# Cross-attention with layer norm in fp32: the mean of the centred weights by a GpSimd sum in place of a matmul, and a reordered start

## The chip, the cores and the metric

One Trainium2 chip, one of its cores. The metric is the device time of one execution in microseconds; the kernel before took 467.0 us (median of 3 runs, 466.4 to 467.17).

## The reference

Gated cross-attention for a batch of 16: `x` is 16 x 100 x 512, the context 16 x 361 x 512, 16 heads of 32, all in float32. Cut to what is computed:

```python
a = layer_norm(ctx, gamma, beta)
Q = (x @ Wq.T).reshape(B, T, 16, 32).transpose(0, 2, 1, 3)
K = (a @ Wk.T).reshape(B, S, 16, 32).transpose(0, 2, 1, 3)
V = (a @ Wv.T).reshape(B, S, 16, 32).transpose(0, 2, 1, 3)
scores = einsum("bhtd,bhsd->bhts", Q, K) * 32 ** -0.5
attn = softmax(where(mask, scores, -inf), axis=-1)
out = einsum("bhts,bhsd->bhtd", attn, V).transpose(0, 2, 1, 3).reshape(B, T, 512) @ Wo.T
return x + tanh(gate) * out
```

## The kernel before, in words

**Products in split form.** A float32 product is made of three matmuls of a rounded type: each operand is the sum of a high part (the value rounded) and a low part (the rest), and high x high, high x low and low x high are added in PSUM (`split_product`, lines 374 to 376). So each operand needs one rounding copy and one subtraction before PE can use it.

**Layer norm in the weights.** The mean of the context over its 512 features is taken out of the K and V weights instead of the context: each weight matrix, scaled by gamma, is centred over its input features (`centre`, line 1061). The mean needs a sum over 512 rows, which lie in four chunks of 128 partitions.

**Stages.** All engines run lists of instructions written out by hand and meet at semaphores. The prelude, which the change touches, is:
- PE warms up with `WARM_UP` = 9 matmuls of ones, each two passes in the trace (line 380).
- First queries (`first_queries`, lines 410 to 425): the first quarter of x (400 columns) by Wq, chunk by chunk of 128 features as they land. Per chunk 4 passes high x high (line 416), 4 with the low weights (419) and 4 with the low x (422).
- Three more quarters of queries, i = 1 to 3, lines 432 to 443: 12 passes per chunk, 4 chunks, results in the banks `ps_w` and `ps_av`, which ACT copies out (`keep_q`, line 717) before the next quarter writes them.
- Between these matmuls stand the weights' sums. `weight_sums` (line 385) sums K's weights behind chunk 1 of quarter 1, and V's behind chunk 1 of quarter 2: the row 32k + 1 of the bank receives the mean's share of chunk k, and the row 32k the share of a bias. ACT copies the bank to SBUF (`keep_part`, line 722). `weight_mean` (line 401) then adds the four rows and spreads the sum over all partitions, by a matmul with a matrix of zeros and ones (`pick_mean`); K's stands behind quarter 1, V's behind chunk 1 of quarter 3.
- VectorE centres a chunk of the weights, reading that mean from PSUM; ACT rounds it (`split_centred_hi`, line 726), VectorE takes the low part (`split_centred_lo`, line 1067). K's four chunks go between the splits of x and the statistics of the first contexts (`layer_norm_stats`, lines 984 and 989); V's come behind the low parts of the first context (`keep_first_nT_lo`, line 1132).
- The first K projection (`k_projection(0, g)`, lines 474 to 478) follows quarter 3 on PE, then the first V projection and the loop over batches.

**Queues around the change.** SP issues all loads: per chunk a piece of Wq (line 297) and one of x (298), then the mask, gamma, beta, the second quarter of x, the K weights, the gate, the third quarter of x (line 249, which waits until VectorE has split the first quarter), contexts and the fourth quarter, the V weights (312). ACT rounds Wq and x of the first quarter (lines 704, 710) and x of the others (710); VectorE subtracts (1050, 1052). GpSimd (POOL) has done nothing by then but build an identity matrix and one small reduction, which brings in its library of code (line 964); in the loop it takes a maximum over all partitions, 64 times (line 973).

The waits that the steps turn on:

```python
def weight_mean(i):                     # PE
    pe.wait_ge(part_kept, i + 1)
def centre(i, k):                       # VectorE
    if k == 0:
        dve.wait_ge(mean_in_psum, i + 1)
def k_projection(b, g):                 # PE
    elif g == G - 1:
        pe.wait_ge(centred, 2 * DC)
def load_xT(i):                         # SP
    if i >= 2:
        sp.wait_ge(xT_lo, DC * (i - 1))
```

Of the kernel before, what the change touches and what calls it, by code (L numbers as in the profile page):

```python
# [16 lines left out]
NEWTON_STEPS = 3  # L17
WARM_UP = 9

# [8 lines left out]
def xattn_program(nc, xT, ctx, ctxT, maskT_in, wqT, wkT, wvT, woT, gamma, beta, gate, outT):  # L28
# [27 lines left out]
    with ExitStack() as stack:  # L56
# [72 lines left out]
        w_centred = maxima_flat[:, 0:2 * D].rearrange("p (k n) -> p k n", k=2)  # L129
        pick_mean = maxima_flat[:, 2 * D:2 * D + P]  # L130

        bg_cols = maxima_flat[:, 2 * D + P:2 * D + 2 * P].rearrange("p (k n) -> p k n", k=DC)
        maskT = recip_bc[:, P:P + SC * B].rearrange("p (c b) -> p c b", c=SC)
        key_count = recip_bc[:, P + SC * B:P + (SC + 1) * B]
        w_part = x_all[:].rearrange("p (i n) -> p i n", i=2)
        x_rows = x_all[:, 0:2 * QCOLS].rearrange("p (i n) -> p i n", i=2)
        k_bias, v_bias = kv_bias[:, 0], kv_bias[:, 1]
# [7 lines left out]
        part_bank = [ps_s[:, 0], ps_s[:, 2]]  # L145
        mean_bank = [ps_s[:, 1], ps_s[:, 3]]

# [40 lines left out]
        wq_hi, wq_lo = sem("wq_hi"), sem("wq_lo")  # L188
        part_in_psum, part_kept, mean_in_psum = sem("part_in_psum"), sem("part_kept"), sem("mean_in_psum")
        centred, w_hi, w_lo = sem("centred"), sem("w_hi"), sem("w_lo")  # L190
# [38 lines left out]
        def _(sp):  # L229
# [66 lines left out]
            for k in range(DC):  # L296
                sp.dma_start(wq_raw[:, k], wqT[k * P:(k + 1) * P]).then_inc(wq_in[k], 16)
                sp.dma_start(xT_raw[0][:, k], xT[k * P:(k + 1) * P, 0:QCOLS]).then_inc(xT_first[k], 16)
            sp.dma_start(mask_u8[:, 0:SC - 1], maskT_in[0:(SC - 1) * P].rearrange("(c p) b -> p c b", p=P)
                         ).then_inc(mask_in, 16)  # L300
# [71 lines left out]
        def _(pe):  # L372
# [23 lines left out]

            def weight_mean(i):
                pe.wait_ge(part_kept, i + 1)
                if i == 0:
                    pe.wait_ge(picks_ready, 1)  # L400
                nc.tensor.matmul(mean_bank[i], pick_mean, w_part[:, i], start=True, stop=True
                                 ).then_inc(mean_in_psum, 1)

            def std_transpose(i, bank):
# [5 lines left out]
            def first_queries(k):  # L410

                dst = [q_banks[0][g][:, 0:QCOLS] for g in range(G)]
                wh, wl = ([w[:, k, g * P:(g + 1) * P] for g in range(G)] for w in (wqh, wql))
                pe.wait_ge(xT_hi, k + 1)
                for g in range(G):
                    nc.tensor.matmul(dst[g], wh[g], nTh[:, k], start=k == 0, stop=False)  # L416
                pe.wait_ge(wq_lo, k + 1)
                for g in range(G):
                    nc.tensor.matmul(dst[g], wl[g], nTh[:, k], start=False, stop=False)
                pe.wait_ge(xT_lo, k + 1)  # L420
                for g in range(G):
                    last = nc.tensor.matmul(dst[g], wh[g], nTl[:, k], start=False, stop=k == DC - 1)
                    if k == DC - 1 and g < G - 1:
                        last.then_inc(q_in_psum, 1)
                return last

            for i in range(QN):
                for k in range(DC):
# [15 lines left out]
                    if i == 0 and k == 3:  # L444
                        pe.wait_ge(maskT_kept, 1)
                        nc.tensor.matmul(count_bank[:, 0:SC * B], ones[:], maskT.rearrange("p c b -> p (c b)"),
                                         start=True, stop=True).then_inc(count_in_psum, 1)
                    elif i == 1 and k == 1:
                        weight_sums(0)
                    elif i == 1 and k == 3:  # L450
                        weight_mean(0)
                    elif i == 2 and k == 1:
                        weight_sums(1)
                    elif i == QN - 1 and k == 1:
                        weight_mean(1)

            def k_projection(b, g):
                if b == 0:

                    if g == 0:  # L460
                        pe.wait_ge(w_lo, DC)
                    elif g == G - 1:
                        pe.wait_ge(centred, 2 * DC)
                elif g == 0:

                    pe.wait_ge(k_kept, G * b - 1)
                    if b >= QB + 2:
                        pe.wait_ge(out_ready, b - QB - 1)
                elif g == 1:
                    pe.wait_ge(k_kept, G * b)  # L470
                else:
                    pe.wait_ge(k_kept, G * b + g - 1)
# [227 lines left out]
        def _(act):  # L700
            def split_xT(i, k):
                if i == 0:
                    act.wait_ge(wq_in[k], 16)
                    nc.scalar.copy(wqh[:, k], wq_raw[:, k]).then_inc(wq_hi, 1)
                    act.wait_ge(xT_first[k], 16)
                elif k == 0:
                    act.wait_ge(xT_in[i % 2], 16 * ((i + 1) // 2))
                if i >= 1:
                    act.wait_ge(xT_used, DC * (i - 1) + k + 1)
                nc.scalar.copy(nTh[:, k], xT_raw[i % 2][:, k]).then_inc(xT_hi, 1)  # L710
# [9 lines left out]
            def keep_part(i):  # L720
                act.wait_ge(part_in_psum, i + 1)
                nc.scalar.copy(w_part[:, i], part_bank[i]).then_inc(part_kept, 1)

            def split_centred_hi(i, k):
# [98 lines left out]
            for k in range(DC):  # L823
                split_xT(0, k)
            for i in range(1, QN):
                split_xT(i, 0)
                if i == QN - 1:
                    split_centred_hi(0, 0)
                    split_centred_hi(0, 1)
                split_xT(i, 1)  # L830
                if i == QN - 1:
                    keep_part(1)
                    split_centred_hi(0, 2)
                    split_centred_hi(0, 3)
                split_xT(i, 2)
                for g in range(G - 1):
# [3 lines left out]
                if i == 1:  # L840
                    act.wait_ge(gate_in, 16)
                    nc.scalar.activation(gate_sb[:, 1:2], gate_sb[:, 0:1], ACT.Tanh).then_inc(gate_ready, 1)
                    keep_part(0)
            for k in range(DC):
                keep_first_nT_hi(k)
# [108 lines left out]
        def _(pool):  # L954
# [10 lines left out]
                                           ).then_inc(library_ready, 1)  # L965
            pool.wait_ge(library_ready, 1)
            for b in range(B):
                for g in range(G):
# [9 lines left out]
        def _(dve):  # L978
# [65 lines left out]
            nc.vector.memset(bg_cols, 0.0)  # L1044
            nc.vector.memset(pick_mean, 0.0).then_inc(setup, 1)

            def split_xT_lo(i, k):
                if i == 0:
                    dve.wait_ge(wq_hi, k + 1)
                    nc.vector.tensor_tensor(wql[:, k], wq_raw[:, k], wqh[:, k], ALU.subtract).then_inc(wq_lo, 1)  # L1050
                dve.wait_ge(xT_hi, DC * i + k + 1)
                nc.vector.tensor_tensor(nTl[:, k], xT_raw[i % 2][:, k], nTh[:, k],
                                        ALU.subtract).then_inc(xT_lo, 1)

            def centre(i, k):

                if k == 0:
                    dve.wait_ge(mean_in_psum, i + 1)
                if DC * i + k >= 2:
                    dve.wait_ge(w_lo, DC * i + k - 1)  # L1060
                nc.vector.scalar_tensor_tensor(w_centred[:, k % 2], (wk_raw, wv_raw)[i][:, k],
                                               gamma_sb[:, k:k + 1], mean_bank[i], ALU.mult, ALU.subtract
                                               ).then_inc(centred, 1)
# [8 lines left out]
            for j in range(HG):  # L1072
                quadrant = HEAD_DIM * j
                nc.vector.memset(pick_mean[quadrant:quadrant + 2], 1.0)
            for g in range(G):
# [3 lines left out]
            for j in range(HG):  # L1079
                op = nc.vector.memset(pick_mean[HEAD_DIM * j:HEAD_DIM * j + 1], 0.0)  # L1080
            op.then_inc(picks_ready, 1)
            split_xT_lo(0, 0)
            split_xT_lo(0, 1)
            split_xT_lo(0, 2)
            split_xT_lo(0, 3)
            dve.wait_ge(mask_in, 32)
# [21 lines left out]
            split_xT_lo(2, 0)  # L1108
            split_xT_lo(2, 1)
            layer_norm_stats(0)  # L1110
            split_xT_lo(2, 2)
            split_xT_lo(2, 3)
            centre(0, 0)
            centre(0, 1)
            split_centred_lo(0, 0)
            split_xT_lo(3, 0)
            centre(0, 2)
            split_centred_lo(0, 1)
            centre(0, 3)
            split_centred_lo(0, 2)  # L1120
            split_xT_lo(3, 1)
            split_centred_lo(0, 3)
            layer_norm_stats(1)
            split_xT_lo(3, 2)
# [287 lines left out]
```

## Time and profile before

| what | before |
|---|---|
| median of 3 runs | 467.0 us |
| the profiled execution | 466.89 us |
| its span, first to last instruction | 465.1 us |
| PE busy | 458.1 us (98%) |
| VectorE (DVE) busy | 374.3 us (80%) |
| ScalarE (ACT) busy | 333.7 us (72%) |
| GpSimd (POOL) busy | 116.8 us (25%) |
| DMA | 45.12 MB, mean 97 GB/s |

Busy time is counted from an instruction's start to its modelled end; matmuls overlap, so a busy PE is not PE at its peak. The profiled execution takes 1.8 us more than its span. Times in timelines count from the start of the span. PE is TensorE's matmuls, SPq the queue from which SP issues its DMAs.

### The profile page before, as it was taken

What the parts mean: (1) busy time and instruction counts of PE and PEld (TensorE: products, weight loads), DVE (VectorE), ACT (ScalarE), POOL (GpSimd) and SP (SyncE); (2) the same over time, 40 slices, a digit from 0 to 9 for tenths busy, and PEclk for the clock granted to TensorE, in tenths of its full rate; (3) what the DMA queues carried; (4) which work ended last, traced back from release to release, by engine and by line L of the source; (5) the groups of instructions that cost most, each with busy time, mean ns of one, the idle gap of its engine ahead of it and who ended that gap; (6) DMA issues with size and microseconds to landing.
All of it is one profiled execution on the core that took longest, in us unless ns stands there. A gap on an engine that the chain in (4) does not pass through costs nothing.

```text
span 465.1 us, 13013 instructions
## 1 busy us (share of the span) xinstructions
PE 458.1 (98%) x5487; PEld 396.6 (85%) x5487; DVE 374.3 (80%) x646; ACT 333.7 (72%) x573; POOL 116.8 (25%) x71
## 2 busy tenths in 40 slices
PE   9999999899999999999999999999999999999997
PEld 9989978688888888888888888888888888889876
DVE  6387979797998799897869787877978597889872
ACT  4463659979788879787968779787576586759650
POOL 0000015042424222232323141212323231425600
PEclk9999999999999999999999999999999999999999
DMA  8987441432223230605142321212122123101101
GB/s 242 316 253 251 128 129 49 145 87 79 91 70 116 76 111 8 197 3 160 42 137 67 120 84 52 89 52 89 35 67 71 42 69 126 53 20 42 38 1 72
DMA packets 31906, 45.12 MB, mean 97 GB/s; under 512 B 5768, under 2 KB 24024, under 8 KB 31848
## 3 DMA queue, kind: packets, MB, share of 16 engines
q1 hardware_dynamic: 31848, 44.29, 30.5%
q8 instruction: 43, 0.70, 0.6%
q14 instruction: 15, 0.12, 0.1%
HBM read 40.24 MB, written 4.02 MB: 95 GB/s over the span
## 4 chain that ended last, share of the span: by engine, by line
PE 87%; DVE 8%; ACT 2%; issue 1%; POOL 1%; DVEq 0%; POOLq 0%; ACTq 0%
PE ps_w L374 21%; PE ps_w L375 19%; PE ps_w L376 19%; PE ps_s L519 10%; PE ps_av L539 6%; PE ps_av L552 2%; DVE probs L1160 2%; DVE maxima L1151 1%; DVE maxima L1155 1%; PE ps_s L374 1%; PE ps_s L375 1%; PE ps_s L376 1%; PE ps_s L380 1%; DVE q_sb L1160 1%; PE ps_s L416 1%
## 5 line engine op out<-in xcount | busy, mean ns | idle before, releaser
L973 POOL PARTITION_ALL_REDUCE maxima<-maxima x64 | 115.7, 1808 | 303.9 <-DVE maxima L1155 303.9
L765 ACT ACTIVATE probs<-ps_s,key_all 128x400 f32<-128x400 f32 x180 | 110.1, 681 | 38.5 <-PE ps_s L519 38.4
L1160 DVE TENSOR_TENSOR probs<-probs,maxima 128x1200 f32<-128x1200 f32 x60 | 83.5, 1392 | 2.3 <-POOL maxima L973 2.3
L772 ACT ACTIVATE probs<-probs 128x1200 f32<-128x1200 f32 x60 | 72.3, 1205 | 16.8 <-DVE probs L1160 16.5
L519 PEld LDWEIGHTS ps_s<-q_sb,kT 32*128 32x128 f32 (+1 forms) x1536 | 46.1, 179 | 15.0 <-issue 14.3
L519 PE MATMUL ps_s<-q_sb,kT 32*128 32x100 f32 (+1 forms) x1536 | 56.9, 277 | 0.0
L1151 DVE TENSOR_TENSOR maxima<-probs 128x400 f32<-128x400 f32 x60 | 35.3, 588 | 24.3 <-ACT probs L765 23.9
L756 ACT ACTIVATE v_all<-ps_w,key_all 128x512 f32<-128x512 f32 (+1 forms) x47 | 31.9, 680 | 25.6 <-PE ps_w L376 25.6
L374 PE MATMUL ps_w<-wqh,wkh 128*128 128x362 f32 x128 | 43.6, 341 | 0.0
L376 PE MATMUL ps_w<-wqh,wkl 128*128 128x362 f32 x128 | 42.3, 331 | 0.0
L375 PE MATMUL ps_w<-wql,wkh 128*128 128x362 f32 x128 | 41.7, 325 | 0.0
L1155 DVE TENSOR_TENSOR maxima<-maxima,probs 128x400 f32<-128x400 f32 x60 | 34.5, 575 | 6.2
L374 PE MATMUL ps_w<-wvh,nTh 128*128 128x512 f32 (+1 forms) x96 | 39.1, 408 | 0.0
L374 PE MATMUL ps_w<-nTh,wkh 128*128 128x362 f32 x112 | 38.2, 342 | 0.0
L375 PE MATMUL ps_w<-wvl,nTh 128*128 128x512 f32 (+1 forms) x96 | 38.1, 396 | 0.0
L376 PE MATMUL ps_w<-wvh,nTl 128*128 128x512 f32 (+1 forms) x96 | 37.8, 394 | 0.0
L374 PE MATMUL ps_w<-wvh,wqh 128*128 128x512 f32 (+1 forms) x92 | 37.7, 410 | 0.1
L375 PE MATMUL ps_w<-nTl,wkh 128*128 128x362 f32 x112 | 36.8, 329 | 0.0
L376 PE MATMUL ps_w<-nTh,wkl 128*128 128x362 f32 x112 | 36.5, 326 | 0.0
L375 PE MATMUL ps_w<-wvl,wqh 128*128 128x512 f32 (+1 forms) x92 | 36.1, 393 | 0.0
L376 PE MATMUL ps_w<-wvh,wql 128*128 128x512 f32 (+1 forms) x92 | 36.1, 392 | 0.0
L1168 DVE TENSOR_TENSOR prob_sums<-probs 128x400 f32<-128x400 f32 x56 | 33.5, 597 | 1.1 <-ACT probs L772 1.1
(176 smaller groups left out, 947.7 us busy)
## 6 DMA issues: line engine op xcount, KB each, us to landing
cT<-in_ctxT SPq DMA_DIRECT2D x32, 361.0 KB, 3.3
ctx_sb<-in_ctx SPq DMA_DIRECT2D x16, 512.0 KB, 3.9
ctx_sb<-in_ctx SPq DMA_DIRECT2D x16, 210.0 KB, 4.4
std_bc<-std_scratch SPq DMA_DIRECT2D x16, 180.5 KB, 3.3
recip_bc<-recip_scratch SPq DMA_DIRECT2D x56, 50.0 KB, 1.9
v_all<-in_xT SPq DMA_DIRECT2D x3, 800.0 KB, 7.3
x_all<-in_xT SPq DMA_DIRECT2D x12, 200.0 KB, 3.3
out_columns_dram<-x_all SPq DMA_DIRECT2D x12, 200.0 KB, 2.6
```

The costliest lines, as they stand in the source:

```text
L374: nc.tensor.matmul(dst, wh, mh, start=start, stop=False)
L375: nc.tensor.matmul(dst, wh, ml, start=False, stop=False)
L376: return nc.tensor.matmul(dst, wl, mh, start=False, stop=stop)
L519: last = nc.tensor.matmul(ps_s[0:rows[c], j, c * T:(c + 1) * T], kT[at, b % 2, g, c * P:c * P + rows[c]], q_sb[at, g, b * T:(b + 1) * T], ...
L756: nc.scalar.activation(v_sb[0:rows[c], b % 2, c], v_bank(b, c)[0:rows[c]], ACT.Identity, scale=key_all[0:rows[c], b, 1, c:c + 1]).then_inc ...
L765: nc.scalar.activation(probs_of(b)[:, g, c].rearrange("p (j t) -> p j t", j=HG), ps_s[:, :, c * T:(c + 1) * T], ACT.Identity, bias=key_all ...
L772: nc.scalar.activation(probs_of(b)[:, g], probs_of(b)[:, g], ACT.Exp, scale=scale).then_inc(probs_ready, 1)
L973: nc.gpsimd.partition_all_reduce(rowmax[:, g % 2], colmax[:, g % 2], P, bass.bass_isa.ReduceOp.max).then_inc(rowmax_ready, 1)
L1151: nc.vector.tensor_tensor(colmax[:, g % 2], probs_of(b)[:, g, 0], probs_of(b)[:, g, 1], ALU.max).then_inc(max_partial, 1)
L1155: nc.vector.tensor_tensor(colmax[:, g % 2], colmax[:, g % 2], probs_of(b)[:, g, 2], ALU.max).then_inc(colmax_ready, 1)
L1160: nc.vector.tensor_tensor(probs_of(b)[:, g], probs_of(b)[:, g], rowmax[:, g % 2:g % 2 + 1].to_broadcast([P, SC, GT]), ALU.subtract).then_i ...
L1168: nc.vector.tensor_tensor(prob_sums[:, g], probs[:, g, 0], probs[:, g, 1], ALU.add).then_inc(partly_added, 1)
```

## The change

- `WARM_UP` is 7 instead of 9.
- SP issues the x chunk ahead of the Wq chunk, and the first Wq chunk in two halves of columns: nine DMAs instead of eight.
- The first quarter of x is rounded by VectorE, not by ACT (`split_first`); ACT rounds only Wq there, the first chunk in halves, and PE's first two passes wait only for the first half. Of the three groups of passes, the one with the low weights is now last.
- `weight_mean` and its matrix are gone. `pick_mean` becomes one column, `picks`. ACT, in `keep_part`, also scales the summed bank by `picks` row by row, so that only the rows of the mean are left (`picked_part`), and POOL adds these over all partitions (`partition_all_reduce`, add, 512 columns) into SBUF (`w_mean`), twice, ahead of its loop. `centre` reads the mean from there.
- The first K projection waits in its third group for the second scaling (its bank is read by it) instead of, in the fourth, for V's centring.
- ACT's order: two chunks of the third x before the first `keep_part`; the rounding of K's centred chunks 0 and 1 behind quarter 1's last copy, 2 and 3 spread over what follows. VectorE's order: the split of chunk 3 of the third x behind the first two centrings, the second context's statistics one place earlier.

```diff
 NEWTON_STEPS = 3
-WARM_UP = 9
+WARM_UP = 7
...
 for k in range(DC):
-    sp.dma_start(wq_raw[:, k], wqT[k * P:(k + 1) * P]).then_inc(wq_in[k], 16)
     sp.dma_start(xT_raw[0][:, k], xT[k * P:(k + 1) * P, 0:QCOLS]).then_inc(xT_first[k], 16)
+    if k == 0:
+        sp.dma_start(wq_raw[:, 0, 0:D // 2], wqT[0:P, 0:D // 2]).then_inc(wq_half_in, 16)
+        sp.dma_start(wq_raw[:, 0, D // 2:D], wqT[0:P, D // 2:D]).then_inc(wq_in[0], 16)
+    else:
+        sp.dma_start(wq_raw[:, k], wqT[k * P:(k + 1) * P]).then_inc(wq_in[k], 16)
 sp.dma_start(mask_u8[:, 0:SC - 1], maskT_in[0:(SC - 1) * P].rearrange("(c p) b -> p c b", p=P)
...
-def weight_mean(i):
-    pe.wait_ge(part_kept, i + 1)
-    if i == 0:
-        pe.wait_ge(picks_ready, 1)
-    nc.tensor.matmul(mean_bank[i], pick_mean, w_part[:, i], start=True, stop=True
-                     ).then_inc(mean_in_psum, 1)
...
 wh, wl = ([w[:, k, g * P:(g + 1) * P] for g in range(G)] for w in (wqh, wql))
-pe.wait_ge(xT_hi, k + 1)
+pe.wait_ge(x0_hi, k + 1)
 for g in range(G):
+    if k == 0 and g == 0:
+        pe.wait_ge(wq_half_hi, 1)
+    elif g == (G // 2 if k == 0 else 0):
+        pe.wait_ge(wq_hi, k + 1)
     nc.tensor.matmul(dst[g], wh[g], nTh[:, k], start=k == 0, stop=False)
+pe.wait_ge(xT_lo, k + 1)
+for g in range(G):
+    nc.tensor.matmul(dst[g], wh[g], nTl[:, k], start=False, stop=False)
 pe.wait_ge(wq_lo, k + 1)
 for g in range(G):
-    nc.tensor.matmul(dst[g], wl[g], nTh[:, k], start=False, stop=False)
-pe.wait_ge(xT_lo, k + 1)
-for g in range(G):
-    last = nc.tensor.matmul(dst[g], wh[g], nTl[:, k], start=False, stop=k == DC - 1)
+    last = nc.tensor.matmul(dst[g], wl[g], nTh[:, k], start=False, stop=k == DC - 1)
     if k == DC - 1 and g < G - 1:
...
         weight_sums(0)
-    elif i == 1 and k == 3:
-        weight_mean(0)
     elif i == 2 and k == 1:
         weight_sums(1)
-    elif i == QN - 1 and k == 1:
-        weight_mean(1)
...
         pe.wait_ge(w_lo, DC)
-    elif g == G - 1:
-        pe.wait_ge(centred, 2 * DC)
+    elif g == 2:
+        pe.wait_ge(part_picked, 2)
 elif g == 0:
...
 def _(act):
-    def split_xT(i, k):
-        if i == 0:
+    def split_wq(k):
+        if k == 0:
+            act.wait_ge(wq_half_in, 16)
+            nc.scalar.copy(wqh[:, 0, 0:D // 2], wq_raw[:, 0, 0:D // 2]).then_inc(wq_half_hi, 1)
+            act.wait_ge(wq_in[0], 16)
+            nc.scalar.copy(wqh[:, 0, D // 2:D], wq_raw[:, 0, D // 2:D]).then_inc(wq_hi, 1)
+        else:
             act.wait_ge(wq_in[k], 16)
             nc.scalar.copy(wqh[:, k], wq_raw[:, k]).then_inc(wq_hi, 1)
-            act.wait_ge(xT_first[k], 16)
-        elif k == 0:
+    def split_xT(i, k):
+        if k == 0:
             act.wait_ge(xT_in[i % 2], 16 * ((i + 1) // 2))
-        if i >= 1:
-            act.wait_ge(xT_used, DC * (i - 1) + k + 1)
+        act.wait_ge(xT_used, DC * (i - 1) + k + 1)
         nc.scalar.copy(nTh[:, k], xT_raw[i % 2][:, k]).then_inc(xT_hi, 1)
...
 nc.scalar.copy(w_part[:, i], part_bank[i]).then_inc(part_kept, 1)
+if i == 0:
+    act.wait_ge(picks_ready, 1)
+else:
+    act.wait_ge(w_mean_ready, i)
+nc.scalar.activation(picked_part, part_bank[i], ACT.Identity, scale=picks).then_inc(part_picked, 1)
...
 for k in range(DC):
-    split_xT(0, k)
+    split_wq(k)
 for i in range(1, QN):
-    split_xT(i, 0)
+    if i != 2:
+        split_xT(i, 0)
     if i == QN - 1:
-        split_centred_hi(0, 0)
-        split_centred_hi(0, 1)
-    split_xT(i, 1)
+        split_centred_hi(0, 2)
+    if i != 2:
+        split_xT(i, 1)
     if i == QN - 1:
         keep_part(1)
-        split_centred_hi(0, 2)
+    split_xT(i, 2)
+    if i == QN - 1:
         split_centred_hi(0, 3)
-    split_xT(i, 2)
     for g in range(G - 1):
...
         nc.scalar.activation(gate_sb[:, 1:2], gate_sb[:, 0:1], ACT.Tanh).then_inc(gate_ready, 1)
+        split_xT(2, 0)
+        split_xT(2, 1)
         keep_part(0)
+    elif i == 2:
+        split_centred_hi(0, 0)
+        split_centred_hi(0, 1)
 for k in range(DC):
...
 pool.wait_ge(library_ready, 1)
+for i in range(2):
+    pool.wait_ge(part_picked, i + 1)
+    pool.sem_inc(waited_pool, 1)
+    nc.gpsimd.partition_all_reduce(w_mean[i], picked_part, P, bass.bass_isa.ReduceOp.add
+                                   ).then_inc(w_mean_ready, 1)
+    pool.wait_ge(w_mean_ready, i + 1)
 for b in range(B):
...
 nc.vector.memset(bg_cols, 0.0)
-nc.vector.memset(pick_mean, 0.0).then_inc(setup, 1)
+nc.vector.memset(picks, 0.0).then_inc(setup, 1)
+def split_first(k):
+    dve.wait_ge(xT_first[k], 16)
+    nc.vector.tensor_copy(nTh[:, k], xT_raw[0][:, k]).then_inc(x0_hi, 1)
+    dve.wait_ge(x0_hi, k + 1)
+    nc.vector.tensor_tensor(nTl[:, k], xT_raw[0][:, k], nTh[:, k], ALU.subtract).then_inc(xT_lo, 1)
+    dve.wait_ge(wq_hi, k + 1)
+    nc.vector.tensor_tensor(wql[:, k], wq_raw[:, k], wqh[:, k], ALU.subtract).then_inc(wq_lo, 1)
 def split_xT_lo(i, k):
-    if i == 0:
-        dve.wait_ge(wq_hi, k + 1)
-        nc.vector.tensor_tensor(wql[:, k], wq_raw[:, k], wqh[:, k], ALU.subtract).then_inc(wq_lo, 1)
-    dve.wait_ge(xT_hi, DC * i + k + 1)
+    dve.wait_ge(xT_hi, DC * (i - 1) + k + 1)
     nc.vector.tensor_tensor(nTl[:, k], xT_raw[i % 2][:, k], nTh[:, k],
...
     if k == 0:
-        dve.wait_ge(mean_in_psum, i + 1)
+        dve.wait_ge(w_mean_ready, i + 1)
     if DC * i + k >= 2:
...
     nc.vector.scalar_tensor_tensor(w_centred[:, k % 2], (wk_raw, wv_raw)[i][:, k],
-                                   gamma_sb[:, k:k + 1], mean_bank[i], ALU.mult, ALU.subtract
+                                   gamma_sb[:, k:k + 1], w_mean[i], ALU.mult, ALU.subtract
                                    ).then_inc(centred, 1)
...
 split_xT_lo(2, 2)
-split_xT_lo(2, 3)
 centre(0, 0)
 centre(0, 1)
+split_xT_lo(2, 3)
 split_centred_lo(0, 0)
+centre(0, 2)
 split_xT_lo(3, 0)
-centre(0, 2)
 split_centred_lo(0, 1)
...
 split_xT_lo(3, 1)
+layer_norm_stats(1)
 split_centred_lo(0, 3)
-layer_norm_stats(1)
 split_xT_lo(3, 2)
```

## Rows read from the trace of the kernel before

**Rows 1.** The page's fourth part: the chain's shares by engine
```profile
PE 87%; DVE 8%; ACT 2%; issue 1%; POOL 1%; DVEq 0%; POOLq 0%; ACTq 0%
```

**Rows 2.** The chain in order of time: start us, us, what (0 to 45 us)
```profile
1.04 4.21 PE ps_s L380 x18
...
5.25 1.33 PE ps_s L416 x4
...
8.36 0.72 PE ps_s L416 x4
...
14.19 0.73 PE ps_s L422 x4
...
25.09 0.86 PE ps_s L401 x2
...
25.95 0.19 PE ps_w L374
...
30.29 0.99 PE ps_s L385 x8
...
40.22 0.86 PE ps_s L401 x2
```

**Rows 3.** ACT timeline: in brackets the idle time before, and what ended it
```profile
3.33 0.62 ACT L704 CAST wqh<-probs 128x512 fp32r<-128x512 f32 x1 [1.33 <-DMA probs<-in_wqT]
...
6.79 0.52 ACT L710 CAST nTh<-v_all 128x400 fp32r<-128x400 f32 x1 [0.73 <-DMA v_all<-in_xT]
...
13.21 1.38 ACT L710 CAST nTh<-v_all 128x400 fp32r<-128x400 f32 x3 [3.46 <-DMA v_all<-in_xT]
...
20.55 0.58 ACT L722 COPY x_all<-ps_s 128x512 f32<-128x512 f32 x1 [2.78 <-PE ps_s L385]
...
21.04 0.95 ACT L710 CAST nTh<-v_all 128x400 fp32r<-128x400 f32 x2
...
25.56 0.49 ACT L717 COPY q_sb<-ps_av 128x400 f32<-128x400 f32 x1
...
56.68 0.69 ACT L756 ACTIVATE v_all<-ps_w,key_all 128x512 f32<-128x512 f32 x1 [1.39 <-PE ps_w L376]
```

**Rows 4.** VectorE (DVE) timeline, columns as in Rows 3
```profile
13.76 0.58 DVE L1052 TENSOR_TENSOR nTl<-v_all,nTh 128x400 fp32r<-128x400 f32 x1 [2.73 <-ACT nTh L710]
...
24.83 0.54 DVE L1052 TENSOR_TENSOR nTl<-v_all,nTh 128x400 fp32r<-128x400 f32 x1
...
26.18 1.40 DVE L1061 SCALAR_TENSOR_TENSOR maxima<-kT,gamma_sb,ps_s 128x512 f32<-128x512 f32 x2
...
29.29 0.69 DVE L1067 TENSOR_TENSOR wkl<-maxima,wkh 128x512 fp32r<-128x512 f32 x1 [1.71 <-ACT wkh L726]
...
43.89 0.54 DVE L1132 TENSOR_TENSOR nTl<-cT,nTh 128x361 fp32r<-128x361 f32 x1 [0.83 <-ACT nTh L739]
...
46.02 0.54 DVE L1132 TENSOR_TENSOR nTl<-cT,nTh 128x361 fp32r<-128x361 f32 x1 [1.59 <-ACT nTh L739]
```

**Rows 5.** DMA issues of SP's queue, and per tensor: count, KB each, us from issue to landing
```profile
10.65 0.37 SPq L249 DMA_DIRECT2D v_all<-in_xT  x1
17.75 0.51 SPq L312 DMA_DIRECT2D probs<-in_wvT  x1
...
v_all<-in_xT SPq DMA_DIRECT2D x1, 800.0 KB, 9.7
...
probs<-in_wvT SPq DMA_DIRECT2D x1, 1024.0 KB, 10.2
```

**Rows 6.** GpSimd (POOL) timeline, columns as in Rows 3
```profile
20.56 0.37 POOL L964 PARTITION_ALL_REDUCE maxima<-ones  x1 [10.98 <-issue]
...
66.20 1.50 POOL L973 PARTITION_ALL_REDUCE maxima<-maxima  x1 [45.27 <-DVE maxima L1155]
...
69.63 2.46 POOL L973 PARTITION_ALL_REDUCE maxima<-maxima  x1 [1.94 <-DVE maxima L1155]
```

**Rows 7.** PE timeline, last chunk of the first K group: start us, us, engine, line, instruction
```profile
46.79 0.33 PE L374 MATMUL ps_s<-nTh,wkh 128*128 128x362 f32 x1
```

More of the change, by code:

```diff
@@ L129, in xattn_program @@
         w_centred = maxima_flat[:, 0:2 * D].rearrange("p (k n) -> p k n", k=2)
-        pick_mean = maxima_flat[:, 2 * D:2 * D + P]
+        picks = maxima_flat[:, 2 * D:2 * D + 1]
         bg_cols = maxima_flat[:, 2 * D + P:2 * D + 2 * P].rearrange("p (k n) -> p k n", k=DC)
@@ L135, in xattn_program @@
         w_part = x_all[:].rearrange("p (i n) -> p i n", i=2)
+        prob_sums_flat = prob_sums[:].rearrange("p g n -> p (g n)")
+        picked_part = prob_sums_flat[:, 0:D]
+        w_mean = [prob_sums_flat[:, (i + 1) * D:(i + 2) * D] for i in range(2)]
         x_rows = x_all[:, 0:2 * QCOLS].rearrange("p (i n) -> p i n", i=2)
@@ L145, in xattn_program @@
         part_bank = [ps_s[:, 0], ps_s[:, 2]]
-        mean_bank = [ps_s[:, 1], ps_s[:, 3]]
         bias_rows = std_rows
@@ L188, in xattn_program @@
         wq_hi, wq_lo = sem("wq_hi"), sem("wq_lo")
-        part_in_psum, part_kept, mean_in_psum = sem("part_in_psum"), sem("part_kept"), sem("mean_in_psum")
+        part_in_psum, part_kept = sem("part_in_psum"), sem("part_kept")
+        part_picked, w_mean_ready = sem("part_picked"), sem("w_mean_ready")
+        x0_hi, wq_half_in, wq_half_hi = sem("x0_hi"), sem("wq_half_in"), sem("wq_half_hi")
         centred, w_hi, w_lo = sem("centred"), sem("w_hi"), sem("w_lo")
@@ L1073, in _ @@
                 quadrant = HEAD_DIM * j
-                nc.vector.memset(pick_mean[quadrant:quadrant + 2], 1.0)
+                nc.vector.memset(picks[quadrant:quadrant + 2], 1.0)
             for g in range(G):
@@ L1079, in _ @@
             for j in range(HG):
-                op = nc.vector.memset(pick_mean[HEAD_DIM * j:HEAD_DIM * j + 1], 0.0)
+                op = nc.vector.memset(picks[HEAD_DIM * j:HEAD_DIM * j + 1], 0.0)
             op.then_inc(picks_ready, 1)
[L1082 to L1085, printed above, removed]
+            for k in range(DC):
+                split_first(k)
             dve.wait_ge(mask_in, 32)
```

## The prediction, made before the changed kernel was run

> **What bounds the kernel now.** I read the chain of waits first, then the PE, ACT, VectorE and POOL timelines, then the queue of DMA issues. All edits lie in the prelude (start, query projections, centring of the K and V weights), which ends in the first K projection; the loop over batches is untouched. In the chain [rows 1] PE holds 87% of the span, and in the prelude almost all of it [rows 2]: warm-up, the first queries, then one matmul behind the other. So a microsecond cut out of PE's prelude is a microsecond, as long as nobody else becomes late. The reader should see in [rows 2] two rates: a 400-column pass takes 0.33 us at first (1.33 / 4, which is 1.2 GHz) and 0.18 us from 8.36 on (0.72 / 4, near the 0.167 of 2.4 GHz).
>
> **Part 1, the two mean matmuls go.** Each is two passes of 0.86 us together on the chain, at 25.09 and at 40.22, and the next query matmul follows at once, at 25.95 [rows 2]. Twice 0.86: **-1.72 us**. Bounds: 0 if PE then waits for someone, 1.72 at most. I take it whole; the next parts look for the waits.
>
> **Part 2, the start.** Two warm-ups less are 4 of the 18 passes, 4 x 4.21 / 18 = 0.94 us; they end at 4.31 instead of 5.25. Does the first data arrive by then? Before, the first DMA (weights, 256 KB, issued at 0.72) was there at 3.33, when ACT starts on it, and ACT took 0.62 for 512 columns [rows 3]. Now x (200 KB) goes first and VectorE rounds it. The rounding is not in the trace as such; below it is a copy of almost nothing, above it the 0.58 of a 128x400 subtraction [rows 4]; I take 0.58, by size its neighbour: 3.33 + 0.58 = 3.9. The half of the weights (128 KB, one issue later, some 0.45) needs ACT for about 0.4 (between nothing and 0.62): about 4.2. So PE starts at about 4.3, and VectorE's set-up is not in the way, since its fills shrink from 128 columns to one. The matmuls that start earlier run at the slow rate if the rate rises at the same moment as before: 0.94 us at 0.33 a pass is 2.8 passes, worth 2.8 x 0.18 = **0.51 us** later on. Had the rate risen with the end of warming, it would be 0.94.
> The Trainium skill, "TensorE: Matmul & The Clock Gate", in its part on the HAM clock gate, says that the warm-up is a stretch of time and no number of matmuls; by that rule it is 0.51, by the other 0.94. I take the lower because nothing in the rows ties the rise to the warm-up's end: the four passes up to 6.58 are slow, and those by 8.36 fast, 1.3 to 3.1 us behind the warm-up.
> Against it stands the order of DMAs: second and later weights (k=1) now come fifth instead of third, behind and with the same 912 KB that before ended with the fourth DMA, whose x ACT awaited until 6.79 [rows 3]; that, or one slot of 0.45 later, plus 0.62 for rounding gives 7.4 to 7.9. PE wants them when the 12 passes of the first chunk are done: before at 8.36 [rows 2], now 0.5 earlier. A stall of about 0. Also every DMA behind is issued one slot (about 0.45) later, with the same bytes ahead. The second x quarter, awaited by ACT until 13.21, is split by VectorE at 14.34 [rows 3, 4]; PE came to it behind its last first query, at 14.19 + 0.73 = 14.92 [rows 2], so up to 0.5 earlier it finds it ready. I take **-0.4 us** for the start; bounds +0.4 (a stalled start) and -0.94.
>
> **Part 3, the longer way of the mean.** Before: sums on PE, copy on ACT (0.58 from 20.55 [rows 3]), matmul, and VectorE centres from 26.18 [rows 4]. Now ACT first splits two quarters' chunks of the third x, which waits for its DMA: issued at 10.65, 9.7 to landing [rows 5], 20.35. Behind it 0.95 for the two splits, 0.58 for the copy, and the new scaling, an activation of 128x512 from PSUM with a scale per row, which took 0.69 elsewhere [rows 3]: POOL is called at 22.57. Its code is there since 20.93 [rows 6]. The sum over partitions by addition, 512 columns, is not in the trace. Nearest are maxima over 400 columns: 1.50 alone, 2.46 beside two-input subtractions of VectorE [rows 6]; times 512 / 400 1.92 to 3.15; nearer ends are 0.37 (2 columns) and, if addition is another program, the upper side is open. I take 1.92, since VectorE then takes statistics of one input: ready at 24.5. VectorE is busy with those statistics and then, until 24.83 + 0.54 = 25.37, with a split [rows 4]. So the first centring moves from 26.18 to about 25.4, and costs nothing; what hides the sum is that work of VectorE's.
> How late may the sum be? VectorE's work from the first centring (26.18) to the end of the fourth split of the keys (46.56) is 20.38 less its idle 1.71, 0.83 and 1.59 [rows 4], 16.25, and 0.54 for the x split that is now queued behind the first two centrings. PE needs that fourth split for the last chunk of the first K group, at 46.79 before [rows 7], 2.12 earlier now, 44.67. So centring may start at 44.67 - 16.79 = 27.9, and the sum may take 5.3 us before PE waits; from there each us costs one. That split behind the centring itself (x of the third quarter, fourth chunk) is due at PE only at about 32.
> The second sum is asked for at some 31 and wanted at 44.4, when V's centring starts: 13 us of cover. On ACT its scaling waits for the first sum, done 5 us before. POOL's queue behind both is empty until 66.20 [rows 6]. PE's new wait (third K group for the second scaling) is over 16 us early; the one it replaces (the V centring) was not binding either.
>
> **Part 4, ACT's queue.** PE's third quarter overwrites banks that ACT must have copied. The last copy was at 25.56 + 0.49 = 26.05 [rows 3]; PE's fourth group of that quarter, at 25.95 + 9 x 0.18 = 27.6 [rows 2], moves to 27.6 - 0.4 - 0.86 = 26.3. ACT's scaling ends at 22.57, the next split 0.5 later at 23.1, just when PE's results arrive, so the last copy moves with PE to 25.65: 0.65 to spare. If the third x lands 0.6 later (its issue waits for VectorE's fourth first split, now behind four roundings), about 0.15 is left. Taken as 0; bound +0.5. The V weights landed at 17.75 + 10.2 = 27.95 [rows 5] and PE sums them at 30.29 - 1.26 = 29.0 [rows 2]: 1 us to spare.
>
> **Sum.** -1.72 - 0.4 = -2.12 us. The profiled execution took 466.89 (span 465.1 and 1.8 around it), 0.11 under the median of 467.0; so 464.8 for such an execution and **464.9** for the median. In the loop everything hangs on PE's scores, and its transfers on what PE, ACT or VectorE have done, so the shift should last to the end.
>
> **Rivals.** About 0.2% (0.93 us) is what a measurement of this kernel can tell from no change.
> A, the forecast, 464.0 to 465.8: 0.68.
> B, a small wait takes the place of the mean matmul: the third x late, ACT's copies late at PE's third quarter, V's weights late, or a sum of some 6 us. For it: margins of 0.15 to 1 us above. Against: each would have to slip. It gives back 0.5 to 1.8: 465.4 to 466.7. 0.15.
> C, the start starves: the k=1 weights come late and the first passes stay longer at the slow rate, where each us of delay costs about 0.45. Start +0.4 instead of -0.4: 465.7 (465.3 to 466.2). 0.07.
> D, slower: addition is a program that POOL must first fetch. Before its first reduction POOL stood 10.98 us [rows 6]; the same again before the sum puts it at 22.57 + 10.98 + 1.92 = 35.5, 7.6 past the 27.9, and PE waits in the first K projection: 467.0 - 2.1 + 7.6 = 472.5. It turns from gain to loss when the sum takes more than 7.4 us from the call (8.4 to be seen). For it: no row shows an addition. Against: one instruction with another operator, and the fetch stands before the first use alone. 0.06.
> The Trainium skill, "GPSIMD Engine Reference", section on instruction dispatch, gives about 6 us for the first call of freshly loaded code; by that figure the sum would be an estimated 7.9 us long and the time about 467.5. Its section on cross-partition work gives 247.7 us for a reduction along partitions at 128x2048, an estimated 62 us here and a kernel of some 520 us; the 1.50 us of 400 columns [rows 6] speaks against that for this instruction.
> E, it does nothing: the shift is swallowed at the loop's start by VectorE or by a transfer. For it: there the chain passes to ACT and VectorE. Against: they start on PE's scores. 466.5 to 467.2: 0.04.
>
> **The numbers.** Below 466.07 lie A, half of B and most of C: 0.79. Within 0.2% the rest of B and C and E: 0.14. Slower: D, with the unseen: 0.07. The range 463.9 to 467.0 holds A, B, C and most of E.
>
> **What the profile after would show.** Right: no mean matmuls in the chain and no PE gap at the second to third quarter; the first K projection's last chunk at about 44.7 instead of 46.79; first passes at about 4.3 at 0.33 us; two additions on POOL of 2 to 3 us, the first at about 22.6; the first centring by 26. Wrong: PE idle in front of the second chunk of the first queries (C), in the third quarter behind ACT (B), or in the first K projection behind VectorE with POOL idle before its first addition (D).

## The result, and the profile after

The changed kernel takes **465.55 us** (median of 18 executions, 464.2 to 467.05); the kernel before, timed beside it, 467.07 (18 executions, 465.85 to 467.96). The ratio is 0.9971, interval [0.996, 0.9983]: faster by 1.5 us where 2.1 were forecast. The profiled execution took 466.38, its span 464.3, so 2.08 lie around the span and no longer 1.8.

The chain in order of time after (columns as in [rows 2]):

```profile
0.72 0.39 SPq L303
1.17 0.42 SPq L306
1.63 3.22 DMA probs<-in_wqT
4.87 0.41 ACT wqh L710
5.33 1.04 PE ps_s L424 x2
6.36 0.74 PE ps_s L427 x4
...
13.66 0.73 PE ps_s L430 x4
...
19.05 0.99 PE ps_s L396 x8
...
28.98 0.99 PE ps_s L396 x8
```

Both mean matmuls are gone. The first queries end at 14.39 (13.66 + 0.73) instead of 14.92, 0.53 earlier; V's sums start at 28.98 and not at 30.29 [rows 2], 1.31 earlier; the second mean matmul then takes the lead to about 2.1. The chain now begins with a load: PE does two passes and then waits for ACT's rounding of the second half of the first weights. PE's timeline shows that wait, and the last chunk of the first K group:

```profile
4.11 1.00 PE L424 MATMUL ps_s<-nTh,wqh 128*128 128x400 f32 x2
5.33 1.04 PE L424 MATMUL ps_s<-nTh,wqh 128*128 128x400 f32 x2 [0.21 <-ACT wqh L710]
...
44.63 0.33 PE L385 MATMUL ps_s<-nTh,wkh 128*128 128x362 f32 x1
```

That chunk starts at 44.63, 2.16 earlier than before [rows 7]; 44.7 was forecast.

The POOL timeline after shows the two sums and, later, the first maximum of the loop:

```profile
19.30 0.37 POOL L984 PARTITION_ALL_REDUCE maxima<-ones  x1 [10.72 <-issue]
21.62 3.26 POOL L991 PARTITION_ALL_REDUCE prob_sums<-prob_sums  x1 [1.95 <-ACT prob_sums L736]
31.41 3.24 POOL L991 PARTITION_ALL_REDUCE prob_sums<-prob_sums  x1 [6.53 <-ACT prob_sums L736]
64.03 1.48 POOL L1000 PARTITION_ALL_REDUCE maxima<-maxima  x1 [29.39 <-DVE maxima L1187]
```

A sum takes 3.26 us, not 1.92. The first starts at 21.62, 0.20 behind the end of ACT's scaling (20.73 + 0.69 = 21.42), so there is no second long stand before it: what POOL waited for ahead of its first reduction (10.72 us) serves the addition too. The first maximum stands at 64.03 instead of 66.20 [rows 6], **2.17 earlier**. So at the loop's start the forecast shift (2.12) is there; at the span's end only 0.8 of it is left. VectorE's timeline after, around the end of the first sum and beside the second:

```profile
24.25 0.54 DVE L1085 TENSOR_TENSOR nTl<-v_all,nTh 128x400 fp32r<-128x400 f32 x1
24.91 1.42 DVE L1094 SCALAR_TENSOR_TENSOR maxima<-kT,gamma_sb,prob_sums 128x512 f32<-128x512 f32 x2
...
31.08 1.87 DVE L1011 BATCH_NORM_STATS2 stats<-ctx_sb 128x6 f32<-128x512 f32 x3
...
33.50 0.70 DVE L1100 TENSOR_TENSOR wkl<-maxima,wkh 128x512 fp32r<-128x512 f32 x1
```

The split ends at 24.79 and the sum at 21.62 + 3.26 = 24.88, and the centring starts at 24.91: VectorE waits for the sum, but 0.1 us at most.

Where the rest of the shift went is seen in PE's timeline and, right behind it, by windows (the stretch in us, its length, PE busy, PEclk, which is the granted clock, then DMA share and GB/s):

```profile
80.76 1.28 PE L543 MATMUL ps_av<-probs,v_all 105*32 105x100 f32 x49
83.93 0.73 PE L543 MATMUL ps_av<-probs,v_all 128*32 128x100 f32 x24 [1.89 <-ACT probs L786]
```
```profile
82.00:84.00 2.00, 0.11 (x8) 1.00 0.78 284
84.00:86.00 2.00, 2.00 (x49) 0.69 0.20 69
86.00:88.00 2.00, 2.00 (x7) 0.50 0.24 24
88.00:90.00 2.00, 2.00 (x13) 0.96 0.87 318
```

PE waits 1.89 us for ACT's probabilities of the first batch, and then runs at the lower level (1.2 GHz of 2.4) until about 88. If PE works all that time, this costs an estimated 2 x (0.31 + 0.50 + 0.04) = 1.7 us. The kernel before has the same wait, at 86.08, of 1.88 us, and in its profiled execution the clock stayed:

```profile
84.00:86.00 2.00, 0.20 (x12) 1.00 0.92 257
86.00:88.00 2.00, 1.92 (x50) 1.00 0.31 113
88.00:90.00 2.00, 2.00 (x11) 1.00 0.02 6
```

So two things were to be explained: whether the change brings the fall of the clock with it, and why the median gains 1.5 and not 2.1. A mean granted clock of 0.996 or below over the whole span marks an execution with the fall, 0.999 to 1.0 one without. After: 9 of 18 with it (median 466.38), 9 without (464.91). Five of the profiles of this document have such a mean. In four (the changed kernel's, and below those of the run again, of x first and of the first weights in two transfers) the fall lies behind this wait; the fifth, with two more sums, has it elsewhere.

### The profile page after: what moved, and what is told of

Same layout as the page of the kernel before. It is cut to its first block, busy times and chain, and to the rows that moved or that the text cites. A ratio compares the mean times of both kernels' runs of the same rounds, so it can differ in the third digit from the quotient of the medians.

```text
span 464.3 us, 13008 instructions
## 1 busy us (share of the span) xinstructions
PE 457.2 (98%) x5479; PEld 396.0 (85%) x5479; DVE 374.4 (81%) x650; ACT 332.8 (72%) x572; POOL 123.6 (27%) x73
## 4 chain that ended last, share of the span: by engine, by line
PE 85%; DVE 9%; ACT 3%; issue 1%; DMA 1%; POOL 1%; SPq 0%; DVEq 0%; POOLq 0%; ACTq 0%
PE ps_w L385 22%; PE ps_w L386 19%; PE ps_w L387 19%; PE ps_s L523 10%; PE ps_av L543 6%; PE ps_av L556 2%; DVE probs L1192 2%; DVE maxima L1183 1%; DVE maxima L1187 1%; PE ps_s L385 1%; PE ps_s L386 1%; PE ps_s L387 1%; DVE q_sb L1192 1%; PE ps_s L424 1%; DMA probs<-in_wqT 1%
```

## The experiments

**The kernel before, run again.** No edit; it asks how often the fall comes there.

> The kernel before, unchanged, timed against itself, to list the mean granted clock of each of its executions. Theory (clock): in the changed kernel about half of the executions have a mean clock of 0.996 and take about 1.7 us more than those at 1.000, since TensorE falls to its lower level behind the 1.9 us in which it waits for the first batch's last exponentials. If the fall is what hides the rest of the gain, the kernel before shows it seldom: at most one execution in five at 0.996, median about 467.0. Rival (both fall alike): as many executions at 0.996 as in the changed kernel, in two groups 1.7 us apart; then the medians of the two kernels differ by the whole 2.1 us of the prelude, which they do not (1.5), and the prelude's gain itself must be smaller than the one profile shows.

467.16 us (466.01 to 468.39, 12 executions). Nine of the 12 had the fall, as had 12 of the 24 executions of before beside it (467.42 against 466.51 without), and 9 of 15 and 5 of 11 in the sets timed later. The theory that before seldom falls is gone; its one profile had been a lucky one. The profile of this run also shows another start, in PE's timeline:

```profile
1.04 3.75 PE L380 MATMUL ps_s<-ones 128*128 128x128 f32 x18 [1.04 <-DVE ones L1039]
4.58 1.00 PE L416 MATMUL ps_s<-nTh,wqh 128*128 128x400 f32 x4
5.42 0.88 PE L419 MATMUL ps_s<-nTh,wql 128*128 128x400 f32 x4
6.14 0.88 PE L422 MATMUL ps_s<-nTl,wqh 128*128 128x400 f32 x4
7.13 1.00 PE L416 MATMUL ps_s<-nTh,wqh 128*128 128x400 f32 x4
...
13.81 0.32 PE L446 MATMUL ps_av<-recip_bc,ones 128*128 128x48 f32 x2
```

The same code has fast passes from within the warm-up on: 18 of them take 3.75 us instead of 4.21 [rows 2], and no slow pass comes behind. PEclk reads 1.00 from the start of the span in every profile, so the rate of these first microseconds is read from the lengths of the passes (0.33 or 0.18 us for 400 columns). The matmul behind the first queries stands at 13.81, in the profile of before at 14.77. In this chain PE is not what binds: it comes to the second chunk at 7.13, when x has landed and ACT has rounded it (a DMA of 4.43 and 0.54 of ACT stand there). The Trainium skill, "TensorE: Matmul & The Clock Gate", Part 1, says that the number of slow matmuls at a kernel's start differs from run to run of the same kernel; these two profiles agree, with 1 us between them. A third profile of the old start, that of before with the fill (next experiment), has fast passes by 4.65 and no wait at the second chunk.

**The wait filled.** Seven matmuls of ones on PE ahead of the values that wait for ACT, in the first batch:

```diff
+if b == 0 and g == G - 1:
+    pe.wait_ge(s_kept, SC * G)
+    for _ in range(FILL):
+        nc.tensor.matmul(ps_s[:, 2, 0:P], ones[:], ones[:], start=True, stop=True)
```

> The changed kernel with seven matmuls of ones (128 columns, some 0.23 us each at the upper clock, 1.6 us in all) on TensorE ahead of the first batch's last group of values, where it waited 1.89 us. Theory (clock): TensorE no longer stands idle there, the clock stays up behind it, no execution at 0.996, all near 464.2 to 465.3, median 464.8, about 0.5% under the kernel before. Rival (the two groups have another cause, such as the start or the end of the kernel): two groups as before, median about 465.5.

> The kernel before with the same seven matmuls of ones in the 1.89 us wait of the first batch's last group of values. Of 24 executions of the kernel before, 12 had a mean clock of 0.996 and took 467.4 on average, 12 had 0.999 or 1.000 and took 466.4. Theory (the fall of the clock behind that wait comes with the place of the wait in time, in either kernel): no execution at 0.996 any more, median near 466.4. Rival (another wait lets the clock fall as well): executions at 0.996 remain.

The changed kernel with it: 465.02 (464.46 to 465.48, 5 executions), ratio 0.9964 [0.9952, 0.9975]. The kernel before with it: 466.1 (465.3 to 466.61, 11 executions), ratio 0.9988 [0.9978, 0.9998]. None of the 16 had the fall. PE's timeline and windows of the changed kernel with the fill:

```profile
82.17 1.83 PE L676 MATMUL ps_s<-ones 128*128 128x128 f32 x14
84.14 0.72 PE L544 MATMUL ps_av<-probs,v_all 128*32 128x100 f32 x24
```
```profile
84.00:86.00 2.00, 1.86 (x51) 1.00 0.39 142
86.00:88.00 2.00, 2.00 (x10) 1.00 0.04 6
```

The idle wait is what lets the clock fall, in both kernels alike. It belongs to the run's spread, not to the change. With the fill on both sides the whole change is worth 466.1 - 465.02 = 1.1 us, by two versions timed beside different executions of before.

**The start alone, and the mean alone.** The kernel before with the two warm-ups less, x first, weights in halves and VectorE's rounding; and the changed kernel with before's start.

```diff
-WARM_UP = 9
+WARM_UP = 7
...
+            for k in range(DC):
+                split_first(k)
```

> The kernel before with the new start alone (seven warm-ups, x ahead of the weights, the first weights in halves, the first x rounded by VectorE, low weights last); the mean stays a matmul. Theory: the second quarter's first matmul at about 14.5 instead of 15.08, the first scores 0.4 to 0.5 us earlier than before (62.13), the time of an execution at clock 1.000 about 466.5. Rival (the start gives nothing, the second quarter's x sets its begin): first scores at 62.1, time as before.

> The changed kernel with the old start (nine warm-ups, weights ahead of x, ACT rounding the first x); the mean is GpSimd's sum. Theory: two times 0.86 us less on TensorE, first scores at about 60.4 instead of 62.13, executions at clock 1.000 at about 465.2. Rival (the parts are not additive, the longer way of the mean costs something that the earlier start hides): first scores later than 60.8 and a wait of TensorE for a copy of ACT at the third quarter's begin.

The start alone: 466.79 (466.03 to 468.72, 11 executions), ratio 1.001 [0.9996, 1.0024]: no gain. The mean alone: 464.18 (463.56 to 466.31, 7 executions), ratio 0.9951 [0.9934, 0.9969], a lower median than that of the whole change, but the intervals overlap and only 2 of the 7 had the fall. The five without it (464.05) lie 2.5 under the twelve of before without it (466.51), more than the two matmuls took; medians of so few are good to about a microsecond. From the unchanged kernel's second profile to this one, both with early fast passes, the first maximum moves from 65.22 to 63.61, 1.61, with the end of the first queries 0.1 later: 1.7 for two mean matmuls of 0.86.

Since starts differ by 1 us between executions of the same code, one pair of profiles does not price a part. These are the first maxima of the loop, in us, in the nine profiles whose start and mean are wholly the old or the new ones, the late sums left out (some of these runs follow below; in each cell they stand in the order of the text):

| | mean by matmul | mean by GpSimd's sum |
|---|---|---|
| old start | 66.20, 65.22, 64.91, 65.70 | 63.61, 64.43 |
| new start | 65.39 | 64.03, 64.23 |

By the averages the sum brings 1.5 us with the old start and 1.3 with the new; the new start brings 0.1 with the matmul and loses 0.1 with the sum.

PE's start in the profile of the start alone:

```profile
1.04 3.35 PE L386 MATMUL ps_s<-ones 128*128 128x128 f32 x14 [1.04 <-DVE ones L1054]
4.07 1.01 PE L426 MATMUL ps_s<-nTh,wqh 128*128 128x400 f32 x2
5.36 0.77 PE L426 MATMUL ps_s<-nTh,wqh 128*128 128x400 f32 x2 [0.29 <-ACT wqh L716]
```

PE starts earlier (4.07), and then waits for the second half of the first weights. In all five profiles with the whole new start PE waits in its first chunk, 0.21 to 0.58 us, four times for this second half and once for the first.

**The mean alone, with the fill.** The best steady version.

> The mean's part alone (old start), and the seven matmuls of ones in the wait: the parts that the runs so far call useful. Theory: start worth nothing, or a loss of 0.3 around the span; sum -1.7 against executions of the kernel before at full clock (466.4) and no execution at 0.996: all between 463.5 and 464.8, median 464.1, 0.6% under the kernel before, and under the changed kernel's 465.55. Rival (the start does give its 0.4): median above 464.9.

464.49 us (464.02 to 464.85, 5 executions, none with the fall), ratio 0.9951 [0.9936, 0.9965]. It beats the kernel before, and its median is 1.06 us under that of the changed kernel (0.9971 [0.996, 0.9983]), though the two intervals still touch. Against the kernel before with the fill, timed beside the same executions of before, this is 466.1 - 464.49 = 1.61 less, in span 464.3 to 462.7, 1.6: the mean's price without the noise of the fall. Here the first centring waits 0.62 us for POOL and starts at 25.18, and PE is not late: some of the room is really there.

**The sum later.** One more addition on POOL ahead of the first sum, then two; the output is the same.

```diff
+                if i == 0:
+                    for extra in range(1):
+                        pool.sem_inc(waited_pool, 1)
+                        nc.gpsimd.partition_all_reduce(w_mean[1], picked_part, P, bass.bass_isa.ReduceOp.add
+                                                       ).then_inc(extra_sum, 1)
+                        pool.wait_ge(extra_sum, extra + 1)
```

> The changed kernel with one more addition of 512 columns (its result is not used) on GpSimd ahead of the first sum, which therefore comes 3.26 us later, at about 28.2 instead of 24.9. The prediction put the latest harmless start of the centring at 27.9. Theory: the centring starts at 28.2, TensorE waits 0.3 to 1 us at most before the first K projection's last chunk (44.6 in the changed kernel). Rival (the first centring is on the path already, since the sum ended at 24.88 and centring began at 24.91): the whole 3.3 us appear at that chunk.

> As before it with two more additions: the first sum at about 31.4. Theory: 3.5 us past the 27.9, so TensorE reaches the first K projection's last chunk about 3.5 us later than 44.6, at 48; each further microsecond costs one. Rival (whole delay on the path): 6.5 us later, at 51. Rival (the cover is longer than worked out): less than 2 us later.

One: 468.08 us, first maximum at 67.33, 3.3 later than after; two: 470.63, at 69.86, 5.8 later. The expectations (1 us at most, and 3.5) missed by more than 2 us each. The first one's rival, that the sum has no room at all, named the 3.3 us that came; but the centring moved by more, 28.97 - 24.91 = 4.06, and the rows show how the 3.3 is made up. VectorE, POOL and PE with one more addition:

```profile
28.97 1.42 DVE L1101 SCALAR_TENSOR_TENSOR maxima<-kT,gamma_sb,prob_sums 128x512 f32<-128x512 f32 x2 [3.13 <-POOL prob_sums L998]
...
34.65 2.62 DVE L1092 TENSOR_TENSOR nTl<-v_all,nTh 128x400 fp32r<-128x400 f32 x1
```
```profile
34.60 3.23 POOL L998 PARTITION_ALL_REDUCE prob_sums<-prob_sums  x1 [5.67 <-ACT prob_sums L737]
```
```profile
46.38 0.41 PE L386 MATMUL ps_s<-nTh,wkh 128*128 128x362 f32 x1 [1.07 <-DVE nTl L1171]
```

The centring is 28.97 - 27.9 = 1.07 past the bound of the prediction. The other 2.05 is one subtraction that takes 2.62 instead of 0.57: the second sum, now later, began 0.05 before it. 1.07 + 2.05 = 3.12 of the 3.3. With two, centring at 31.50 is 3.6 past, and a subtraction at 37.18 again takes 2.62 beside the sum at 37.13: 5.65 of the 5.8. PE has other waits on the way: 1.02 us for ACT's copies of a quarter of queries with one addition, since ACT's roundings of the centred weights now stand ahead of them; with two, 1.18 for a split of x and 2.49 for those copies, behind which the granted clock reads 0.56 and 0.59 from 38 to 42 us. They are not added, since at the first K projection PE stands behind VectorE's split of the keys again, for 1.07 us in the row above and, with two, until 48.91, 0.15 behind the end of that split. So the bound of 27.9 held, in one execution each, but it is followed by a second cost.

**The 0.3 us around the span.** All versions with the whole old start have 1.74 to 1.85 us around it, all with the whole new start 2.06 to 2.19. Three versions of the kernel before change one thing each, and have one execution each: three more semaphores; x ahead of the weights; the first weights by two transfers.

> The kernel before with three more semaphores that nobody uses. In kernels with the old start the time of an execution is 1.75 to 1.79 above the span, in those with the new start 2.05 to 2.15. Theory (more semaphores cost time around the span): 2.1 above. Rival (it is something of the DMAs at the start): 1.78.

> The kernel before with x issued ahead of the weights in each of the four pairs, and nothing else. Theory (the first DMA sets the time ahead of the span): 2.1 above the span. Rival: 1.78. For the start itself: ACT still rounds the weights first, so the first query pass cannot start earlier than before (4.8 to 5.25), and the second chunk's weights come fourth, at about 6.8, its passes at about 7.5 at the earliest.

> The kernel before with the first weights in two DMAs of 128 KB, and nothing else. Theory (one more DMA, with 1 KB rows, in front sets the time around the span): 2.1 above. Rival: 1.78. Everything behind is issued 0.47 later: the second chunk's data land 0 to 0.5 later.

None has it: 466.18 with a span of 464.4, 468.34 with 466.6, 468.36 with 466.6. The last two have the fall of the clock, so their times decide nothing; but both show PE waiting at the second chunk or the first data (0.56 and 0.54 us), in executions with early fast passes. Then the changed kernel with the fill and before's loads, so that of the start only VectorE's rounding, the seven warm-ups and the order of passes stay:

```diff
-                    if k == 0 and g == 0:
-                        pe.wait_ge(wq_half_hi, 1)
-                    elif g == (G // 2 if k == 0 else 0):
+                    if g == 0:
                         pe.wait_ge(wq_hi, k + 1)
```

> The changed kernel with the ones-matmuls in the gap, but with the loads of before: weights first, then x, each chunk's weights by one transfer. What is left of the new start is its compute part: the first x rounded by VectorE, seven warm-up passes, the low weights rounded last. Theory (the compute part of the start is worth nothing net, and the 0.3 us around the span come from the order and the halves of the loads together): time less span 1.75 to 1.85 us, median 464.4 to 464.8 us, as with the whole old start (464.49). Rival 1 (the 0.3 us come with the compute part): time less span 2.05 to 2.15, median 464.7 to 465.1. Rival 2 (the compute part gains the 0.4 us of the prediction, which the loads then gave back): time less span 1.8, median near 464.1.

464.76 us (464.11 to 465.15, 6 executions, none with the fall), ratio 0.9955 [0.9938, 0.9971]; time less span 2.08 to 2.16, span 462.6. The extra 0.3 comes with the compute part of the start, and rival 1 holds. The span is that of the old start (462.7), so that part gains nothing inside it either. Which of its edits brings the 0.3 stays open: the first 1.2 us of the spans look alike, and the time lies where the trace has no rows.

## Why the prediction was right or wrong

**Part 1, the mean matmuls: right.** -1.72 was forecast; the fill on both sides gives -1.6, the two profiles with early fast passes -1.7, and the averages of the first maxima -1.5 and -1.3.

**Part 2, the start: this is the step that failed.** -0.4 was forecast. Measured alone the start gave no gain, and the first maxima give it -0.1 and +0.1. Two things in its working did not hold. First, the gain was worked out from one execution, in which the fast rate came behind the warm-up, so that an earlier PE bought 0.51 us of later fast passes; the run again shows that this moment moves, and with an early one less warming gives nothing: where the first query passes are fast already, the second quarter of queries begins at 13.62 to 14.05 with the old start (three profiles) and at 14.32 and 14.72 with the new. Second, it asked when the first half of the weights would be there, and did not price the second half. After, that half lands at 1.63 + 3.22 = 4.85 and is rounded by 5.28; PE has done its two passes by then and waits, 0.21 us here and up to 0.58 in other executions. How much each of the two took is not shown: with before's loads, where the profile has no such wait, the span (462.6) is no shorter than with the old start (462.7).

The profiled pair hides this by luck: its first queries end 0.53 earlier, near the forecast. But over all profiles the second quarter begins at 14.30 in the mean with the old start (six, 13.62 to 14.90) and at 14.45 with the new (five, 14.12 to 14.72). The sum also kept 1.8 us around the span, which became 2.1. So the error is -0.4 forecast against about 0 inside the span and +0.3 outside it. With both, the sum reads -1.72 + 0 + 0.3 = -1.4 against the measured -1.52, and medians of 5 to 18 executions whose starts differ by 1 us don't settle the last 0.1.

**Part 3, the sum on GpSimd: right in its effect, wrong in its size.** 3.26 us lies above the upper bound of 3.15; 512 / 400 of the maximum's 1.50 was the wrong neighbour. It cost next to nothing, since the call came at 21.42, 1.15 before the forecast 22.57 (ACT starts on the third x at 19.39 and not at 20.35), and since centring had room to 27.9. That room is real, as the later sum shows, but it was counted as if POOL and VectorE did not hinder each other: past it the second sum falls beside a subtraction, 2.05 more.

**Part 4, ACT's queue: 0, as forecast.** No wait of PE behind ACT shows in the second or third quarter after.

**The shift to the end.** The forecast that it lasts was not visible in the profiled pair: its 2.17 at 64 us became 0.8 since one profile had the fall of the clock and the other had not. Between executions without the fall the spans differ by 464.7 - 462.8 = 1.9, so there most of it lasts. That the pair shows 2.17 at 64 us where 2.12 was forecast is in part luck, since the first maximum of the unchanged kernel itself stood at 66.20 in one execution and at 65.22 in the other.

**The rivals.** A is what came, in its upper part (465.55 of 464.0 to 465.8). The number alone does not choose it, as 465.55 also lies in the ranges of B and C; the rows do. B and E are refuted by the first maximum, 2.17 earlier, and by PE's timeline, which shows no wait between 14 and 62 us. C was right that the start gains nothing; but late weights of the second chunk, its path, do not show in the profile after, where PE waits for the second half of the first weights. D is refuted: two additions of 3.26 us, no stand before them. Where the sum exceeds its room the kernel does get slower, as D said, from 27.9 on; the two late sums show it at 468.08 and 470.63.

## What to carry to other kernels

A reduction over partitions taken off TensorE cost nothing here, as it went to an idle GpSimd and its consumer had other work in between; put the sum where VectorE reads one input, not beside a two-input subtraction. Don't cost a start by one profiled execution: read the start in several, since the moment of the fast rate moves, and ask for every piece of the first data when it is ready, not only for the first. Where a short idle wait stands in front of busy stretches of TensorE, fill it with matmuls that nobody needs: here the fall cost about half of the executions 0.9 us (before: 467.42 against 466.51) to 1.5 (after: 466.38 against 464.91), and with the fill none had it.

## What the runs showed of the hardware that was not expected

- A subtraction of two inputs (128x400) on VectorE took 2.62 us instead of 0.57 when it started 0.05 us after a GpSimd sum (two runs, the same 2.62). Two more subtractions came into a sum later and took 2.24 and 0.83; their rows, from the kernel with two more additions and from the mean alone with the fill, are:

```profile
24.90 3.23 POOL L995 PARTITION_ALL_REDUCE prob_sums<-prob_sums  x1 [0.20 <-POOL prob_sums L995]
25.33 2.24 DVE L1092 TENSOR_TENSOR nTl<-v_all,nTh 128x400 fp32r<-128x400 f32 x1
```
```profile
21.89 3.26 POOL L981 PARTITION_ALL_REDUCE prob_sums<-prob_sums  x1 [1.90 <-ACT prob_sums L726]
23.72 0.83 DVE L1069 TENSOR_TENSOR nTl<-v_all,nTh 128x400 fp32r<-128x400 f32 x1
```

All four end 2.66 to 2.67 us behind the start of the sum. Statistics of one input beside a sum kept their 1.87, and a subtraction that started 2.09 us into the sum (33.50 against 31.41) kept its 0.70. So the sum hinders during its first 2.1 us (34.60 to about 34.65 + 2.05 = 36.70). The other way round, two sums that began 0.16 and 0.18 us into such a subtraction took 3.51 and 3.45. The Trainium skill, "SBUF — State Buffer", section on the two separate sides, says that GpSimd and VectorE share a port pair that is locked, and that with two inputs from SBUF the later one waits for the whole instruction; the trace agrees that it waits, and differs in how long: 2.1 of the sum's 3.23 us. Spans on POOL are rough in this profile, so the sum's own end may be off.
- The fast passes began at 4.6 us or before in one execution of the unchanged kernel and near 7 in another, by their lengths, and the granted clock fell behind a wait of 1.9 us in some executions and not in others of the same code (12 of 24 and 9 of 12 before, 9 of 18 after, 3 of 11 with the new start alone, 2 of 7 with the new mean alone).
- The time around the span changed from 1.8 to 2.1 us with the start's compute part, though the first instructions of the span did not move.
